# Causal attention's scores in 32-row products, maxima of one sequence subtracted by GpSimd, and a new order of calls

**Profiler page.** The page is one execution under the profiler, slowest core; times in us unless marked ns, Lnnn a source line. Parts: engine busy times, 40 slices in busy tenths (PEclk is TensorE's granted clock), DMA queues, the critical chain, the costliest instruction groups (busy, mean ns, idle before and its releaser), DMA issues.

```text
span 183.6 us, 3362 instructions; the slowest of 8 cores (180.2 to 183.6 us)
## 1 busy us (share of the span) xinstructions
PE 166.9 (91%) x1132; PEld 145.8 (79%) x1132; DVE 126.1 (69%) x358; ACT 94.9 (52%) x249; POOL 85.8 (47%) x113
## 2 busy tenths in 40 slices
PE   7599979989899999979899999799996999998773
PEld 7299968768668789959799899699993995997552
DVE  4452883596985957471598599999988397667352
ACT  2101586447478969542833676487533468302510
POOL 3200696050546573491366798699707022043250
PEclk9999999999999999999999999999999999999978
DMA  6799999996000006700000000000000000000001
GB/s 110 195 376 314 343 326 367 315 345 221 10 0 2 4 0 175 302 0 0 0 0 5 0 0 4 0 0 4 2 2 0 0 4 0 0 4 0 0 2 57
DMA packets 4241, 16.00 MB, mean 87 GB/s; under 512 B 1120, under 2 KB 1536, under 8 KB 3200
## 3 DMA queue, kind: packets, MB, share of 16 engines
q1 hardware_dynamic: 3936, 15.72, 26.4%
q10 hardware_dynamic: 288, 0.07, 0.2%
HBM read 15.53 MB, written 0.26 MB: 86 GB/s over the span
## 4 chain that ended last, share of the span: by engine, by line
PE 63%; DVE 14%; POOL 6%; issue 6%; ACT 4%; DMA 4%; SPq 0%; DVEq 0%; POOLq 0%; ACTq 0%
PE PS L884 18%; PE PS L1190 12%; PE PS L1064 6%; DMA on_chip_aw<-aw 4%; PE PS L1218 4%; PE PS L1046 3%; PE PS L1027 3%; DVE on_chip_xn L1427 3%; PE PS L1205 3%; POOL on_chip_halves L465 2%; POOL on_chip_ln_rs L394 2%; DVE on_chip_X L1741 2%; PE PS L1297 2%; PE PS L953 2%; PE PS L896 2%
## 5 line engine op out<-in xcount | busy, mean ns | idle before, releaser
L1190 PE MATMUL PS<-on_chip_halves 128*128 128x256 f32 x258 | 35.4, 287 | 0.3 <-POOL on_chip_halves L465 0.3
L1190 PEld LDWEIGHTS PS<-on_chip_halves 128*128 128x128 f32 x258 | 32.6, 191 | 1.3 <-POOL on_chip_halves L465 0.7
L465 POOL TENSOR_TENSOR on_chip_halves<-on_chip_e_gu,on_chip_halves 128x512 fp32r<-128x512 f32 x16 | 22.0, 1372 | 6.6 <-ACT on_chip_halves L654 6.3
L394 POOL TENSOR_TENSOR on_chip_ln_rs<-on_chip_ln_varsb,on_chip_mhalf 128x1 f32<-128x1 f32 x12 | 7.0, 580 | 27.2 <-DVE on_chip_ln_varsb L1422 27.1
L551 ACT ACTIVATE on_chip_xnT<-PS 128x256 f32<-128x256 f32 x12 | 4.6, 384 | 20.6 <-PE PS L896 20.0
L1741 DVE SCALAR_TENSOR_TENSOR on_chip_X<-PS,on_chip_comb_sb,on_chip_X 128x256 f32<-128x256 f32 x34 | 14.8, 475 | 0.5 <-PE PS L1205 0.2
L575 ACT ACTIVATE on_chip_work<-on_chip_work,on_chip_low 128x128 f32<-128x128 f32 x32 | 10.2, 390 | 8.0 <-DVE on_chip_low L1454 8.0
L1218 PE MATMUL PS<-on_chip_halves 128*128 128x256 f32 x90 | 13.2, 284 | 1.2 <-POOL on_chip_halves L470 1.2
L755 ACT ACTIVATE on_chip_work<-PS 128x256 f32<-128x256 f32 (+1 forms) x22 | 8.3, 379 | 9.1 <-PE PS L1190 8.3
L1218 PEld LDWEIGHTS PS<-on_chip_halves 128*128 128x128 f32 x90 | 11.8, 192 | 1.4 <-POOL on_chip_halves L470 1.4
L1723 DVE TENSOR_TENSOR on_chip_work<-PS,on_chip_work 128x256 f32<-128x256 f32 (+1 forms) x22 | 9.3, 420 | 5.2 <-ACT on_chip_work L755 5.0
(11 more groups left out here) (206 smaller groups left out, 420.7 us busy)
## 6 DMA issues: line engine op xcount, KB each, us to landing
on_chip_e_gu<-e_gu SPq DMA_DIRECT2D x4, 1024.0 KB, 25.1
on_chip_e_dn<-e_dn SPq DMA_DIRECT2D x4, 512.0 KB, 27.4
on_chip_s_gu<-s_gu SPq DMA_DIRECT2D x1, 1408.0 KB, 17.6
on_chip_aw<-aw SPq DMA_DIRECT2D x2, 512.0 KB, 8.3
on_chip_xw<-xw SPq DMA_DIRECT2D x1, 1024.0 KB, 10.9
on_chip_mw<-mw SPq DMA_DIRECT2D x1, 1024.0 KB, 14.6
on_chip_late<-l_vg SPq DMA_DIRECT2D x1, 1024.0 KB, 7.0
on_chip_s_dn<-s_dn SPq DMA_DIRECT2D x1, 768.0 KB, 20.7
```

The costliest lines, as they stand in the source:

```text
L394: gp.tensor_tensor(ln_rs[:, i:i + 1], ln_var[:, i:i + 1], mhalf[:, 0:1], ALU.pow)\
L465: gp.tensor_tensor(half_of(wgu_low[b % NW], b), gate_up_of(b), half_of(wgu_high[b % NW].bitcast(F32), b), ALU.subtract).then_inc(S["w_low" ...
L1190: m = pe.matmul(ps, half_of(w[b % NW], b)[:, g, c, :], x[:, c, :, :].rearrange("p t k -> p (t k)"), start=(i == 0), stop=(i == len(steps) ...
```

**Timings so far.**

- Time, median of 3 runs: 184.03 us (183.78 to 184.08)
- Profiled execution, its own time: 185.42 us
- Its span on the slowest core: 183.6 us (cores: 180.2 to 183.6)
- TensorE busy (weight loads): 166.9 us, 91% (145.8 us)
- VectorE busy: 126.1 us, 69%
- ScalarE busy: 94.9 us, 52%
- GpSimd busy: 85.8 us, 47%
- Chain that ended last, by engine: TensorE 63%, VectorE 14%, GpSimd 6%, issue 6%, ScalarE 4%, DMA 4%

**Computes.**

```python
def _L0_attn_ref(x, Wq, Wk, Wv, Wo, bo, rel_emb):
    h, hd = (16, x.shape[-1] // 16)
    q = (x @ Wq).reshape(b, s, h, hd).transpose(0, 2, 1, 3)
    k = (x @ Wk).reshape(b, s, h, hd).transpose(0, 2, 1, 3)
    v = (x @ Wv).reshape(b, s, h, hd).transpose(0, 2, 1, 3)
    r = jnp.arange(s)
    dist = jnp.clip(jnp.abs(r[None, :] - r[:, None]), 0, 16)
    a_k = rel_emb[dist]
    scores = jnp.einsum('bhqd,bhkd->bhqk', q, k) * a_k
    scores = jnp.where(causal, -jnp.inf, scores)
    attn = jax.nn.softmax(scores / np.sqrt(hd), axis=-1)
    ctx = jnp.einsum('bhqk,bhkd->bhqd', attn, v)
    ctx = ctx.transpose(0, 2, 1, 3).reshape(b, s, h * hd)
    return ctx @ Wo + bo
...
x = x + _L0_attn_ref(_layernorm(x), ...)
x = x + _L0_xattn_ref(_layernorm(x), ctx_1024, ctx_1024, ...)
x = x + _L0_ffn_ref(_layernorm(x), ...)
x = x + _L1_attn_ref(_layernorm(x), ...)
x = x + _L1_xattn_ref(_layernorm(x), ctx_1024, ...)
x = x + _L1_ffn_ref(_layernorm(x), ...)
```

**Patch.** The keys of each sequence are split into even and odd heads (`par`, a mask of two columns), by VectorE, for both sequences: 512 elements per row and sequence. A score product then covers the 32 rows of two heads and 256 columns; four such products, on rows 0 to 31, 32 to 63, 64 to 95 and 96 to 127, write four different PSUM banks. The two sequences now have four banks each. The value products are calls of their own, behind the scores. For sequence 0 GpSimd subtracts the row maxima and ScalarE then takes one exponential over four heads; sequence 1 keeps the bias form. The order of calls of all engines changes, in the later stages too; two calls of `keep_warm` before the first weights land are longer or new.

```diff
+N_CONST = _lay(CONST_AT, (("ident", P), ("hmask", HC), ("par", 2), ...
+        "par": p // HD % 2 == np.arange(2)[None, :],
...
+        def a_bank(t, g):
+            return PS[:, 4 * t + g, :]
+        def a_score(t, h):
+            c, r, half = h // HC, h % HC // 2, h % 2
+            return a_bank(t, r)[:, (2 * c + half) * P:(2 * c + half + 1) * P]
+        def by_pool(t, g):
+            return t == 0
...
 gpsimd
-            def a_keys_by_head(c):
-                gp.wait_ge(S["ld_const"], 2 * DMA)
-                gp.wait_ge(S["a_kT"], 2)
-                gp.tensor_tensor(by_head[:, 1, c * HC:(c + 1) * HC, :], over(kT[:, 1, c, :], 1, HC),
-                                 over(hmask, 2, P), ALU.mult).then_inc(S["a_kh"], 1)
+            def a_shift(t, g):
+                hs = slice(4 * g, 4 * g + 4)
+                gp.wait_ge(S["a_top"], t * 4 + g + 1)
+                gp.tensor_tensor(sc[:, t, hs, :], sc[:, t, hs, :], over(top[:, t, hs], 2, P), ALU.subtract)\
+                    .then_inc(S["a_shift"], 1)
...
 scalar
             def a_exp(t, g):
-                act.wait_ge(S["a_low"], t * 4 + g + 1)
-                for h in range(4 * g, 4 * g + 4):
-                    k = act.activation(sc[:, t, h, :], sc[:, t, h, :], ACT.Exp, bias=low[:, t, h:h + 1],
-                                       scale=float(HD) ** -0.5)
+                scale = float(HD) ** -0.5
+                if by_pool(t, g):
+                    act.wait_ge(S["a_shift"], g + 1)
+                    hs = slice(4 * g, 4 * g + 4)
+                    k = act.activation(sc[:, t, hs, :], sc[:, t, hs, :], ACT.Exp, scale=scale)
+                else:
+                    act.wait_ge(S["a_low"], g + 1)
+                    for h in range(4 * g, 4 * g + 4):
+                        k = act.activation(sc[:, t, h, :], sc[:, t, h, :], ACT.Exp, bias=low[:, t, h:h + 1], scale=scale)
...
 tensor
-            def a_kv(t):
+            def a_k(t):
...
+            def a_values(t):
+                pe.wait_ge(S["a_kh"], t + 1)
                 pe.wait_ge(S["ld_aw2"], DMA)
...
-            def a_scores(t, g):
...
-                pe.matmul(PS[:, g, :], ident_r, hide4.rearrange("p h k -> p (h k)"), start=True, stop=False)
...
-                    m = pe.matmul(PS[:, g, :], qT[:, g // 2, :], by_head[:, t, 4 * g:4 * g + 4, :].rearrange(
-                        "p h k -> p (h k)"), start=False, stop=True)
-                else:
-                    pe.wait_ge(S["a_qh"], g // 2 + 1)
-                    for h in range(4 * g, 4 * g + 4):
-                        m = pe.matmul(PS[:, g, (h % 4) * P:(h % 4 + 1) * P], by_head[:, t, h, :],
-                                      kT[:, t, h // HC, :], start=False, stop=(h % 4 == 3))
+            def a_scores(t):
+                pe.wait_ge(S["masks"], 3)
                 if t:
+                    pe.wait_ge(S["a_v"], 2)
+                    pe.wait_ge(S["a_qT"], 2)
+                for r in range(PAIRS):
+                    pe.matmul(a_bank(t, r), ident_r, hide4.rearrange("p h k -> p (h k)"), start=True, stop=False)
+                pe.wait_ge(S["a_qT"], t + 1)
+                pe.wait_ge(S["a_kh"], t + 1)
+                for c in range(DC):
+                    for r in range(PAIRS):
+                        m = pe.matmul(a_bank(t, r)[:, c * 2 * P:(c + 1) * 2 * P], a_qT[of_pair(r), t, c, :],
+                                      a_km[of_pair(r), t, c].rearrange("p h k -> p (h k)"), start=False,
+                                      stop=(c == DC - 1))
                 m.then_inc(S["a_s_ps"], 1)
...
             a_q(0)
-            a_kv(0)
-            a_kv(1)
-            a_scores(0,0)
+            a_k(0)
+            a_k(1)
+            a_scores(0)
+            a_values(0)
             a_q(1)
-            a_scores(0,1)
-            a_scores(0,2)
+            a_values(1)
             a_turn(0,0)
+            a_scores(1)
+            a_av(0,0)
+            a_turn(0,1)
+            a_turn(0,2)
+            a_turn(0,3)
+            a_av(0,1)
+            a_av(0,2)
+            a_av(0,3)
             x_k()
-            a_scores(0,3)
...
-            gate_up(0)
             pe.wait_ge(S["ln_T"], nth(L_E, T - 1))
...
             m.then_inc(S["r_ps"], 1)
+            gate_up(0)
...
 vector
-            def a_split(t, c):
+            def a_split(t):
                 dv.wait_ge(S["ld_const"], 2 * DMA)
-                dv.wait_ge(S["a_q_ps"], t + 1)
-                dv.tensor_tensor(by_head[:, t, c * HC:(c + 1) * HC, :],
-                                 over(PS[:, own(t), c * P:(c + 1) * P], 1, HC), over(hmask, 2, P), ALU.mult)\
-                    .then_inc(S["a_qh"], 1)
+                dv.wait_ge(S["a_k_ps"], t + 1)
+                dv.tensor_tensor(a_km[:, t], over(two(PS[:, 4 + t, 0:D]), 2, 2), over(over(par, 1, DC), 3, P), ALU.mult)\
+                    .then_inc(S["a_kh"], 1)
```

More of the change, by code:

```diff
@@ L57, in _lay @@
     return at
-N_CONST = _lay(CONST_AT, (("ident", P), ("hmask", HC), ("means", 2 * P), ("trim", P), ("tri16", NE * NE), ("ones", P)))
+N_CONST = _lay(CONST_AT, (("ident", P), ("hmask", HC), ("par", 2), ("means", 2 * P), ("trim", P), ("tri16", NE * NE), ("ones", P)))
 N_MADE = CONST_AT["hmask"][0]
@@ L148, in row @@
             return rows[:, at:at + n]
-        ident, hmask, means, trim, ones = (const_of(n) for n in ("ident", "hmask", "means", "trim", "ones"))
+        ident, hmask, par, means, trim, ones = (const_of(n) for n in ("ident", "hmask", "par", "means", "trim", "ones"))
         tri16 = const_of("tri16").rearrange("p (a b) -> p a b", a=NE)
@@ L318, in ln_ps, with of_pair @@
         def ln_ps(layer, t):
-            bank = {L_X: 6, L_E: 6}.get(layer, 4) + t
+            bank = own(t) if layer == L_X else (6 if layer == L_E else 4) + t
             return PS[:, bank, 0:D]
         def own(t):
[L326 to L330, removed]
+            return 4 * t
+        S_BANK = (1, 2)
+        PT_BANK = (5, 6)
+        O_BANK = ((0, 3), (4, 7))
+        VL_BANK = (3, 1)
+        PAIRS = 4
+        def of_pair(r):
+            return slice(r * 2 * HD, (r + 1) * 2 * HD)
+        def a_bank(t, g):
[5 more added lines that the diff above has]
+            return t == 0
         GQ = 4
@@ L471, in dn_low @@
                     .then_inc(S["dn_low"], 1)
-            a_keys_by_head(0)
+            a_shift(0,0)
+            a_shift(0,1)
+            a_shift(0,2)
+            a_shift(0,3)
             bias(L_A,0,"a_bo")
-            a_keys_by_head(1)
+            ln(L_X,0)
             bias(L_A,1,"a_bo")
@@ L498, in _ @@
             x_levels(0)
+            x_levels(1)
             x_shift_low(1,2)
-            x_levels(1)
+            bias(L_X,0,"x_bo")
             x_sum_low(1,3)
+            dn_low(0)
             x_shift_low(1,3)
+            dn_low(1)
             w_low(0)
             w_low(1)
+            w_low(2)
+            bias(L_X,1,"x_bo")
+            dn_low(2)
             ln(L_E,0)
-            dn_low(0)
-            w_low(2)
             ln(L_E,1)
-            dn_low(1)
-            dn_low(2)
             for b in range(NW, NB):
@@ L535, in _ @@
             ln(L_M,0)
+            bias(L_M,0,"m_bo")
             ln(L_M,1)
-            bias(L_M,0,"m_bo")
             bias(L_M,1,"m_bo")
+            bias(L_F,0,"f_b")
+            bias(L_F,1,"f_b")
             ln(L_F,0)
             ln(L_F,1)
-            bias(L_F,0,"f_b")
-            bias(L_F,1,"f_b")
         @block.scalar
@@ L551, in copy_T, with a_queries @@
                 act.activation(xnT[:, :, t, :], two(ln_ps(layer, t)), ACT.Copy).then_inc(S["ln_T"], 1)
[L553 to L559, removed]
+            def a_queries(t):
+                act.wait_ge(S["a_q_ps"], t + 1)
+                act.activation(a_qT[:, t], two(PS[:, 6 + t, 0:D]), ACT.Copy).then_inc(S["a_qT"], 1)
             def a_vals(t):
-                act.wait_ge(S["a_kv_ps"], t + 1)
+                act.wait_ge(S["a_v_ps"], t + 1)
                 act.wait_ge(S["filled"], 3)
@@ L671, in _ @@
             copy_T(L_A,1)
-            a_keys(0)
+            a_queries(0)
+            a_vals(0)
+            a_queries(1)
             a_exp(0,0)
-            a_keys(1)
-            a_vals(0)
+            a_vals(1)
+            x_sig()
             a_exp(0,1)
             a_pTs(0,0)
-            x_sig()
-            x_k()
             a_exp(0,2)
-            a_queries()
+            a_exp(0,3)
             a_pTs(0,1)
-            a_exp(0,3)
             a_pTs(0,2)
@@ L686, in _ @@
             a_exp(1,0)
-            a_vals(1)
+            a_exp(1,1)
+            a_exp(1,2)
             a_ctxT(0)
-            a_exp(1,1)
+            x_k()
             a_pTs(1,0)
-            a_exp(1,2)
             a_pTs(1,1)
+            a_pTs(1,2)
+            a_exp(1,3)
             copy_T(L_X,0)
-            a_exp(1,3)
+            a_pTs(1,3)
             x_q(0)
-            a_pTs(1,2)
-            a_pTs(1,3)
+            x_exp(0,0)
+            a_ctxT(1)
             x_exp_low(0,0)
-            a_ctxT(1)
```

(140 more changed lines are left out.)

120 lines of the change are left out of this document (50 added, 70 removed).

**After the run.** New time over old: 0.963, so faster.

The changed kernel takes 177.1 us (177.09 and 177.16), against 184.03 us for the kernel before. The ratio is 0.963 (95% interval 0.960 to 0.966), so the change saves 6.9 us.

The account below looks back on a forecast made before the run. The prediction took TensorE's dense queue to bound the first 45 us. From 184.0 us it took 5 for products abreast and 1 for the earlier start, added 1 for new waits: 179.0; it predicted 179.2 us, between 176.8 and 182.6.

Parts of the forecast that it names:

- Products abreast, 5 us: Causal attention's scores: 8.3 us of products become about 2.1 us if four overlap; 5 us counted as saved.
- the discount to 5 us for overlap: Causal scores: TensorE loses 6.2 us by busy time, some overlapping neighbours, so only 5 us was counted.
- the case that they run one after the other: Causal score products do not overlap and cost 8.2 us; only the earlier start remains, time near 182.5 us.
- First maxima 2 to 3 us earlier, of which 1 us was counted: Opening stretch of 6.58 us: keys and queries no longer wait behind value products; the sum takes 1 us off.
- New waits, 1 us more: Causal attention: the change may cost TensorE 1 us of new waits, added to the time.
- the queue as dense: First 45 us: TensorE, busy 5.00 of 5.00 us in both stretches shown, is the limit; work leaving its queue saves time.
- GpSimd's work an even trade: Causal attention: GpSimd gives up two splits of 1.9 us and takes four subtractions estimated at 1.0 us each.
- The later order of calls counted as zero, within 1 us: Stages behind the cross attention's first scores: the reordered calls change nothing, within 1 us.
- The sum: Whole kernel: 184.0 us, less 5, less 1 for the earlier start, plus 1 for new waits, gives 179.0 us.
- The start of the cross attention's first scores: At 44.23 us before; claimed about 5 us earlier, passed on by the remaining stages as a serial chain.

**Why the prediction held, and where its sum was off.**

**The main cause.** The kernel became 6.9 us faster (184.03 to 177.1 us) mainly because the causal attention's score products, each over 32 rows, run four abreast. A sequence's eight products of 256 columns take 1.08 us. With the same products over all 128 rows they ran one after the other and took 3.45 us per sequence, and the median core's span rose from 174.1 to 178.6 us: 4.5 of the 7.2 us that the median core gained over the kernel before (181.3 us).

**Products abreast, 5 us: right.** The forecast left open whether four products would overlap, and counted 5 us of the path if they did. Abreast they take 2.15 us for both sequences, against 2.1 us forecast. What they replaced was smaller than the forecast had it: one after the other they take 6.9 us, not 8.2, and on the chain of the kernel before the old form took some 7.0 us (four groups of 0.89 to 0.91 us, four of 0.86 us). So the queue lost 4.8 us and not the 6.2 us of busy time, and the discount to 5 us for overlap met it. The factor was 3.2 (3.45 / 1.08), not 4. The Trainium skill, page "TensorE: Matmul & The Clock Gate", section "Part 3: Packing small matmuls — row/col tiling", gives a measured factor of 3.07 for four row tiles at 512 columns, and this trace, with 256 columns, is near it. That the saving would reach the end of the kernel was right too: with the products over all 128 rows the cross attention's first scores came 4.6 us later, and the median core 4.5 us. The time forecast for the case that they run one after the other, near 182.5 us, was also met: that kernel's ratio of 0.991 to the kernel before makes 182.3 us.

**First maxima 2 to 3 us earlier, of which 1 us was counted: the counted size nearly right, one cause missing.** On one core that ran at full clock in both profiles the first maxima came at 13.1 us instead of 14.6. The keys and queries do run in 2.68 us without the value products between them, and this opening stretch ends 2.4 us earlier (11.06 against 13.46 us). The forecast left out what follows them: the products that preload the causal mask now stand ahead of the first scores for all four banks (0.92 us instead of 0.23), and those scores are a whole sequence's and not one group's (1.08 us instead of 0.89). The forecast had no term for the dummy products either. On three of eight cores of the kernel before the granted clock fell to 0.50 around the first real products, after TensorE had stood partly idle; the change lengthens the dummy products ahead of the weights, and no core fell. Put back to their short form alone they cost the median core 1.8 us (174.1 to 175.9), with seven of eight cores at 0.50 and the first 24 product instructions at 4.54 us instead of 2.68 on one of them. Given to the kernel before alone they saved 0.9 us. The price of the long form is visible as well: on the core compared, the first real product starts at 8.38 us instead of 7.41, since the dummies stand in its way.

**New waits, 1 us more: wrong in sign.** TensorE's queue got fewer waits there. The forecast had read the queue as dense from two full stretches; between them and behind them it was not. From the first maxima to the first cross attention scores a full-clock core needs 20.9 us instead of 27.3; the score products explain some 5 us of that (6.1 to 1.07 us). On that core TensorE was idle for 0.9 us both between 20 and 25 us and between 35 and 40 us before; in the changed kernel it is idle for 0.13 us in the 20 us from 15 to 35 us. Both idle times can be read in the trace of the kernel before. Ahead of the first, VectorE's scaling of four maxima took 1.81 us while GpSimd ran a split of 1.90 us over 1024 elements, ScalarE's exponentials waited for such scalings, and TensorE for the exponentials; ahead of the second, the normalisation's scaling of 256 elements took 1.92 us beside another GpSimd split of 1.90 us, where its shortest took 0.40 us. The change takes the first kind of split away from GpSimd, and the scaling of maxima now takes 0.17 us. The page "GPSIMD Engine Reference" of the Trainium skill, section "1. Specifications", says that GpSimd's SBUF interfaces are shared with VectorE, with contention for VectorE instructions in a two-port mode or with two SBUF inputs. The durations fit such contention; these scalings have one large SBUF input, and no run here shows in which mode they ran. What the waits were worth was not isolated by a run of its own.

**GpSimd's work an even trade: nearly right.** The subtraction was estimated at 1.0 us and takes 1.04 us. Without it, and with sixteen small exponentials in its place, the way to the first cross attention scores is 0.7 us longer and the median core 0.4 us slower. So it is a small gain and not zero.

**The later order of calls counted as zero, within 1 us: held as a net, by effects that cancel.** The expert stage is 1.1 us shorter (57.4 to 56.3 us). Some 0.6 to 0.7 us of that is the router's product moved ahead of the first expert block, since a table load of ScalarE and the rounding of the third block's weights hang on the router's result: with that place alone put back the stage took 56.9 to 57.0 us. The other 0.4 us has no experiment. The cross attention got 0.6 us longer, with eight more instructions of the causal attention's value products (0.8 us) inside it, and the last stages 0.4 us longer.

**The sum.** The sum gave 179.0 us, the forecast was 179.2, the measurement 177.1, only 0.3 us above the low end of the range. The 2.1 us between them are the dummy products' part in holding the clock (0.9 to 1.8 us), the waits that fell where 1 us was added for them, and the expert stage's 1.1 us, less the 1.0 us that the other late stages gave back; these overlap. The start of the cross attention's first scores shows the same: about 5 us earlier was forecast, and on the core compared it came 7.8 us earlier (41.87 to 34.05 us). With four parts put back together (abreast products, long dummies, GpSimd's subtraction, the router's place) the median core was at 180.4 us, so they hold 6.3 of its 7.2 us. The remaining reordering has a gain of its own up to the cross attention: with the four parts put back, cores at full clock take 30.8 and 31.3 us from the first real product to the first scores, where the kernel before takes 34.5. How much of it reaches the end stays open, since the median core says 0.9 us, and the time of that kernel, 186.37 us, points the other way.

**What to carry to other kernels.**

Where heads are narrow and a product over 128 rows multiplies zeros, look at products over 32 rows on four groups of rows and four banks: here they ran 3.2 times as fast, and in a stage in which TensorE is full nearly all of the 4.8 us that they saved came out at the end (4.5 us on the median core). Look at the granted clock in short stretches around the first real product on every core: falls of some 3 us there cost 1 to 2 us, and whether dummy products are long enough shows only there. Look as well for VectorE operations that last as long as a GpSimd operation beside them, since a full queue can still hide such waits between two full stretches. Where one result starts a table load and a chain on other engines, issue its product ahead of bulk work that can fill the wait.

**What the runs showed of the hardware.**

- The granted clock fell to 0.50 around the first real products on 3 of 8 cores (kernel before), on 7 of 8 (the change with short dummies) and on 5 of 8 (the change with four parts put back, short dummies among them), and on 0 of 8 in each of five profiles with 20 dummy products. Idle time ahead of the products did not always bring the fall: core 2 of the kernel before had TensorE busy for 0.58 us from 7 to 8 us and for none from 8 to 9 us, and kept 1.00. The cores differ in when the weights land: 7.41 us was the first product's start on one, 9.23 us on another.
- Sixteen product instructions over 32 rows and 256 columns took 1.08 us on four groups of rows, and 3.45 us over 128 rows, while the record of one instruction showed about 0.4 us in both. The record of one instruction therefore does not show the gain.
- A VectorE operation on 4 columns took 1.81 us beside a GpSimd operation of 1.90 us, and 0.17 us without one. All eight cores of the kernel before show such lengths three times (1.80 or 1.81, 1.68 and 1.67 or 1.68 us), and the same operation took 0.17 us all 32 times in the changed kernel.
- Falls of the clock later in the kernel hit single cores in every kernel. With all eight cores counted the slowest one sets the time, so the time of the slowest core is a noisier measure of a change than the median core: with the products one after the other, the times ran from 181.95 to 184.34 us and the median cores of the same executions from 178.1 to 179.0 us.
